# Later lags and a new order of the parts in the software pipeline of a graph layer

### Which function is being tuned?

```python
n = layernorm(x)                                   # (128, 128, 128)
h = layernorm(n) * gamma + beta
conv = (adj @ h) @ W_rel + b_rel + h @ W_root
x1 = x + n + relu(conv)
y = layernorm(x1)
scores = y @ Wg.T + bg                             # 8 experts
top, idx = top_k(scores, 2); p = softmax(top)
out = x1 + sum_k p[k] * (relu(y @ W1[idx[k]].T + b1[idx[k]]) @ W2[idx[k]].T + b2[idx[k]])
```

### What does the change do?

The whole pipeline of stage A is one step longer. Forming x1 and all that follows it for a group comes one step later, and the order of the parts within a step changes on DVE, ACT and PE. On PE the transposition of n moves from the step before to the step of its own group, and the products `rel` and `root` become one part. The work on each group and its instructions are the same. Stage B is untouched.

```diff
-        A_LAG = 3
+        A_LAG = 4
@@ POOL
-                if runs(t, c, 3, GROUPS):
-                    scatter(t, c - 3)
+                if runs(t, c, 4, GROUPS):
+                    scatter(t, c - 4)
@@ ACT, step
+                if runs(t, c, 1, GROUPS):
+                    rel_out(t, c - 1)
                 if runs(t, c, 0, GROUPS):
                     hT_out(t, c)
+                if c == 0:
+                    skip_x(t, c)
                 if runs(t, c, -1, GROUPS):
                     norm_x(t, c + 1)
+                if runs(t, c, 2, GROUPS):
+                    x1T_out(t, c - 2)
+                if c >= 0 and runs(t, c, -1, GROUPS):
                     skip_x(t, c + 1)
-                if runs(t, c, 1, GROUPS):
-                    x1T_out(t, c - 1)
-                if runs(t, c, 0, GROUPS):
-                    rel_out(t, c)
-                x_too, y_too = runs(t, c, -2, GROUPS), runs(t, c, 1, GROUPS)
+                x_too, y_too = runs(t, c, -2, GROUPS), runs(t, c, 2, GROUPS)
                 if x_too or y_too:
                     roots(t, c, x_too, y_too)
@@ DVE, step (start-up parts cut)
+                if not first:
+                    now(x_stats, -2)
                 if x_too or y_too:
                     recip(t, c, x_too, y_too)
-                now(codes, 3)
+                now(x1, 2)
                 if x_too or y_too:
                     shifts(t, c, x_too, y_too)
-                now(buckets, 3)
-                now(x_stats, -2)
-                now(place, 3)
                 if y_too:
                     score_mul(t, c)
-                now(place_int, 3)
+                now(y_stats, 2)
                 if y_too:
                     score_add(t, c)
-                now(x1, 1)
+                    meta_norm(t, c)
                 now(x_aggr, -2)
-                now(y_stats, 1)
-                now(top, 2)
-                now(y_aggr, 1)
-                now(find, 2)
-                if y_too:
-                    meta_norm(t, c)
+                now(top, 3)
+                now(y_aggr, 2)
+                now(find, 3)
+                now(place, 4)
                 if x_next or y_now:
                     vars_(t, c, x_next, y_now)
-                now(meta_gate, 2)
+                now(meta_gate, 3)
+                now(place_int, 4)
+                now(codes, 3)
+                now(buckets, 3)
@@ PE, step
-                now(rank_after, 4)
+                now(turn_n, 0)
+                now(conv, 1)
+                now(rank_after, 5)
+                now(rank, 4)
                 now(turn_x1, 2)
-                now(root, 1)
-                now(gate, 2)
-                now(conv, 1)
-                now(rank, 3)
-                now(rel, 0)
+                now(rel_root, 0)
-                now(turn_n, -1)
+                now(gate, 2)
```

More of the change, by code:

```diff
@@ L679, in step @@
             def step(t, c):
+                if runs(t, c, 1, GROUPS):
+                    rel_out(t, c - 1)
                 if runs(t, c, 0, GROUPS):
-                    if c == 0:
+                    if isinstance(t, int) and c == 0:
                         act.wait_ge(norm_loaded, 16 * 2)
                     hT_out(t, c)
+                if c == 0:
+                    skip_x(t, c)
                 if runs(t, c, -1, GROUPS):
                     norm_x(t, c + 1)
+                if runs(t, c, 2, GROUPS):
+                    x1T_out(t, c - 2)
+                if c >= 0 and runs(t, c, -1, GROUPS):
                     skip_x(t, c + 1)
-                if runs(t, c, 1, GROUPS):
-                    x1T_out(t, c - 1)
-                if runs(t, c, 0, GROUPS):
-                    rel_out(t, c)
-                x_too, y_too = runs(t, c, -2, GROUPS), runs(t, c, 1, GROUPS)
+                x_too, y_too = runs(t, c, -2, GROUPS), runs(t, c, 2, GROUPS)
                 if x_too or y_too:
@@ L795, in vars_ @@
                 if y_too:
-                    dve.wait_ge(ymv_done, i)
+                    dve.wait_ge(ymv_done, i - 1)
                 at_least(dve, root_ready, i + 2)
@@ L834, in score_mul @@
                 i = num(t, c)
-                dve.wait_ge(gate_done, i - 1)
+                dve.wait_ge(gate_done, i - 2)
                 nc.vector.tensor_tensor(score_m[:, :, :], ps_gate[:, 0:GB * E].rearrange("p (b e) -> p b e", b=GB),
@@ L839, in score_add @@
             def score_add(t, c):
-                dve.wait_ge(scored, num(t, c) - 1)
+                dve.wait_ge(scored, num(t, c) - 2)
                 nc.vector.tensor_tensor(score[:, :, :], score_m[:, :, :], b_gate_s[:, :].unsqueeze(1).to_broadcast([P, GB, E]),
@@ L844, in meta_norm @@
             def meta_norm(t, c):
-                i, r = num(t, c), (c - 2) % RING
+                i, r = num(t, c), (c - 3) % RING
                 dve.wait_ge(scale_ready, i + 2)
@@ L912, in now @@
                         part(t, c - lag)
-                x_too, y_too = runs(t, c, -1, GROUPS), runs(t, c, 2, GROUPS)
-                x_next, y_now = runs(t, c, -2, GROUPS), runs(t, c, 1, GROUPS)
+                x_too, y_too = runs(t, c, -1, GROUPS), runs(t, c, 3, GROUPS)
+                x_next, y_now = runs(t, c, -2, GROUPS), runs(t, c, 2, GROUPS)
+                first = c <= 1
+                if not first:
+                    now(x_stats, -2)
                 if x_too or y_too:
                     recip(t, c, x_too, y_too)
-                now(codes, 3)
+                now(x1, 2)
                 if x_too or y_too:
                     shifts(t, c, x_too, y_too)
-                now(buckets, 3)
-                now(x_stats, -2)
-                if c == 0:
+                if first:
+                    now(x_stats, -2)
+                if c == -1:
+                    split_bias()
+                if y_too:
+                    score_mul(t, c)
+                if isinstance(t, int) and c == 0:
                     dve.wait_ge(rows_picked, 3)
@@ L928, in step @@
                     nc.vector.tensor_copy(b_rel3[:, :, :], b_sum[:, :].unsqueeze(1).to_broadcast([P, GB, P])).then_inc(bias_ready, 1)
-                now(place, 3)
-                if y_too:
-                    score_mul(t, c)
-                now(place_int, 3)
+                    dve.wait_ge(gate_mean_done, 1)
+                    nc.vector.tensor_tensor(w_gate_c[:, :], w_gate_s[:, :], ps_gate[:, 0:E], ALU.add).then_inc(gate_w_ready, 1)
+                now(y_stats, 2)
                 if y_too:
                     score_add(t, c)
-                now(x1, 1)
+                    meta_norm(t, c)
                 now(x_aggr, -2)
-                now(y_stats, 1)
-                now(top, 2)
-                now(y_aggr, 1)
-                now(find, 2)
-                if y_too:
-                    meta_norm(t, c)
+                now(top, 3)
+                now(y_aggr, 2)
+                now(find, 3)
+                now(place, 4)
                 if x_next or y_now:
                     vars_(t, c, x_next, y_now)
-                now(meta_gate, 2)
[L946 to L951, removed]
+                now(meta_gate, 3)
+                now(place_int, 4)
+                now(codes, 3)
+                now(buckets, 3)
             run_a(dve, step)
@@ L1234, in turn_n, with rel_root @@
                 last.then_inc(nT_done, 1)
-            def rel(t, c):
+            def rel_root(t, c):
                 g, p = num(t, c), c % 2
@@ L1244, in rel @@
                 last.then_inc(rel_done, 1)
-            def root(t, c):
-                g, p = num(t, c), c % 2
                 at_least(pe, x1_ready, g - 1)
```

### Where does the old version spend its time?

The page is one execution under the profiler, slowest core; times in us unless marked ns, Lnnn a source line. Parts: engine busy times, 40 slices in busy tenths (PEclk is TensorE's granted clock), DMA queues, the critical chain, the costliest instruction groups (busy, mean ns, idle before and its releaser), DMA issues.

```text
span 751.1 us, 24866 instructions
## 1 busy us (share of the span) xinstructions
PE 719.6 (96%) x6283; PEld 694.5 (92%) x6299; DVE 630.6 (84%) x3834; ACT 440.1 (59%) x1476; POOL 448.4 (60%) x556
## 2 busy tenths in 40 slices
PE   8999999997599999999999999999999999999995
PEld 5999999997299999999999999999999999999994
DVE  6999999998878888888888888888888888877663
ACT  6999999995044444444444444444444444445884
POOL 4377777766645555555555555555566767654875
PEclk8999999999699999999999999999999999999998
DMA  5455555531422413133153432534652325361563
GB/s 160 128 152 153 150 152 150 153 106 53 136 69 84 119 36 99 39 100 98 36 170 109 144 113 88 161 99 133 196 175 66 98 63 165 113 219 42 99 129 29
DMA packets 46356, 86.02 MB, mean 115 GB/s; under 512 B 11024, under 2 KB 14864, under 8 KB 46272
## 3 DMA queue, kind: packets, MB, share of 16 engines
q1 hardware_dynamic: 29232, 55.47, 25.0%
q0 software_dynamic: 17040, 29.60, 14.2%
HBM read 183.28 MB, written 18.94 MB: 269 GB/s over the span
## 4 chain that ended last, share of the span: by engine, by line
PE 73%; DVE 20%; issue 2%; ACT 1%; DMA 1%; POOL 1%; POOLq 0%; ACTq 0%; DVEq 0%
PE bank L1342 18%; PE bank L1319 18%; PE bank L1327 15%; PE bank L1351 15%; PE bank L1305 3%; DVE xstat L766 3%; DVE ystat L781 3%; DVE rows_s L830 3%; DVE which L860 2%; DVE mv L774 1%; DVE top L853 1%; DVE mv L788 1%; DVE coef L810 1%; DVE placed L889 1%; DMA routed_rows<-rows_s,place_i 1%
## 5 line engine op out<-in xcount | busy, mean ns | idle before, releaser
L723 ACT ACTIVATE h_a<-bank,w1a 128x128 f32<-128x128 f32 x512 | 146.0, 368 | 247.5 <-PE bank L1319 247.5
L594 POOL DMA_INDIRECT out_rows<-y_s,xin x128 | 125.8, 983 | 160.6 <-DVE y_s L1143 153.3
L1151 DVE TENSOR_SCALAR h_b<-bank,w1b 128x128 f32<-128x128 f32 x512 | 144.1, 344 | 28.3 <-PE bank L1327 28.1
L561 POOL DMA_INDIRECT routed_rows<-rows_s,place_i x128 | 123.1, 962 | 61.3 <-issue 45.2
L577 POOL DMA_INDIRECT xin<-routed_rows,place_in x128 | 123.6, 966 | 44.9 <-issue 44.9
L1342 PE MATMUL bank<-w2a,h_a 128*128 128x128 f32 x1024 | 136.0, 276 | 1.8 <-issue 1.6
L1319 PE MATMUL bank<-xT,w1a 128*128 128x128 f32 x1024 | 136.2, 276 | 0.6 <-ACT xT L733 0.6
L1327 PE MATMUL bank<-xT,w1b 128*128 128x128 f32 x1024 | 136.0, 276 | 0.0
L1351 PE MATMUL bank<-w2b,h_b 128*128 128x128 f32 x1024 | 135.3, 275 | 0.0
L1342 PEld LDWEIGHTS bank<-w2a,h_a 128*128 128x128 f32 x1024 | 124.6, 192 | 3.1 <-issue 2.8
L1319 PEld LDWEIGHTS bank<-xT,w1a 128*128 128x128 f32 x1024 | 125.4, 193 | 0.8 <-ACT xT L733 0.8
(11 more groups left out here) (161 smaller groups left out, 1280.6 us busy)
## 6 DMA issues: line engine op xcount, KB each, us to landing
w2a<-in_w SPq DMA_DIRECT2D x128, 320.0 KB
w2b<-in_w SPq DMA_DIRECT2D x128, 320.0 KB
w1a<-in_w SPq DMA_DIRECT2D x128, 258.0 KB
w1b<-in_w SPq DMA_DIRECT2D x128, 258.0 KB
x_in<-in_x SPq DMA_DIRECT2D x32, 256.0 KB
adj_in<-in_adj SPq DMA_DIRECT2D x32, 256.0 KB, 2.8
w2x<-in_w SPq DMA_DIRECT2D x7, 320.0 KB, 3.2
routed_rows<-rows_s,place_i POOLq DMA_INDIRECT x128
```

The source lines that it names most:

```text
L561: pool.indirect_dma_start(out=routed, out_offset=bass.IndirectOffsetOnAxis(ap=place_i[:, r, b:b + 1], axis=0), in_=rows_s[:, r, b, :].bitc ...
L594: pool.indirect_dma_start(out=out, out_offset=bass.IndirectOffsetOnAxis(ap=xin[:, r, META_ID:META_ID + 1].bitcast(I32), axis=0), in_=y_s[: ...
L723: last = nc.scalar.activation(h_a[:, p, k * P:(k + 1) * P], ps_ha[p][:, k * P:(k + 1) * P], ACT.Relu, bias=b1[:, H + k:H + k + 1])
L1151: last = nc.vector.tensor_scalar(h_b[:, p, k * P:(k + 1) * P], ps_hb[p][:, k * P:(k + 1) * P], w1b_s[p][:, H + k:H + k + 1], 0.0, ALU.add, ...
```

### How long did it take before?

| | before |
|---|---|
| median of 3 runs | 752.83 us |
| the profiled execution | 752.83 us |
| its span | 751.1 us |
| PE busy | 719.6 us (96%) |
| DVE busy | 630.6 us (84%) |
| ACT busy | 440.1 us (59%) |
| POOL busy | 448.4 us (60%) |
| granted TensorE clock, mean | 0.981 |

### What was predicted before the run?

The prediction took DVE to bound stage A's steps, with ACT, PE and POOL close behind. From 752.8 us it took 5.5 for shorter steps and added 2.5 for the extra step, giving 749.8 us, range 746.3 to 755.0.

### Did it help?

Slower: a run takes 0.59% more time than it did.

The changed kernel takes 757.43 us (median of 10 runs) against 753.63 us for the kernel before (median of 10 runs next to it). The ratio is 1.0059 with a 95% interval of 1.0038 to 1.0080: slower by 0.6%, about 4.4 us (the two medians lie 3.8 us apart).

The account below looks back on a forecast made before the run.

Parts of the forecast that it names:

- DVE bounds a step, the other engines need 5.0 to 5.1 us, and the new order makes the step 5.13 us: Stage A's full steps: filling DVE's dependent chains cuts 5.32 us by 0.19 for some 30 steps, 5.5 us less.
- The scatters that follow don't change: End of stage A, behind the last place: POOL's scatters and stage B were left as they are, adding nothing to the sum.
- The extra step costs 2.5 us, as the steps at the end have little work: Stage A's pipeline, one step longer: the last x1 comes a DVE step after the last conv, adding 2.5 us.
- From the last x1 to the last place stays 8.3 us: End of stage A: the distance from the last group's x1 to its place was left at 8.3 us.
- The other side: Stage A: reordered rings between ACT, PE and DVE wait again, step 5.3 us, extra step 3 us; 756 us, slower chance 0.20.

### Why was the prediction wrong?

Main cause: stage A ends when POOL has issued its last scatter, and in the changed kernel that came 6.56 us later (205.26 instead of 198.70 us). The groups' places reach POOL later in the full steps (group 27: 177.84 instead of 171.62 us), and POOL, which needs 5.06 us for the four scatters of a group, can't catch up at the end. The longer pipeline alone has this price: one extra step of lag, with the old order kept, gave ratio 1.0054 (1.0035 to 1.0074), almost all of the 1.0059 (1.0038 to 1.0080) of the whole change, and put the last scatter 3.4 us later. In the single traces the new order cost another 3.2 us on top of the lag: it saved 2.4 us in 27 steps, and lost 1.6 us at the start, 3.0 us between x1 and place, and 1.0 us at the end. The ratios don't show this second part, so its size is less sure.

The sum in the profiled executions, at the last scatter, is: first x1 5.03 us later (16.99 to 22.02); 27 steps 1.81 us less (144.40 to 142.59); from x1 to place 3.00 us more (10.23 to 13.23, as the placing now comes late in the step); from the place of group 27 to the last scatter 0.34 us more. That makes 6.56 us. Everything behind the last scatter then took 552.4 us in both.

The prediction counted up to the last place, where it forecast 3.0 us less (5.5 us won in the steps, 2.5 lost by the extra one), and let the rest follow unchanged. The last place came 0.8 us later, and the last scatter 5.8 us later still. So two of its steps failed, one by 3.7 us and one by 5.8 us, and either alone would have turned the sign.

**DVE bounds a step, the other engines need 5.0 to 5.1 us, and the new order makes the step 5.13 us.** The first part was right. The third was mis-sized: 0.19 us less than 5.32 was forecast, and the median became 5.26 us, 0.07 less than 5.33, worth 1.8 us in 27 steps and not 5.5 in some 30. DVE was full in both (busy 52.77 and 52.85 of 53.3 us), which leaves it no room for a step much under 5.2 us. The gaps of 0.10 to 0.15 us that the prediction wanted to fill were partly the throughput of those operations: behind the reciprocal the next operation still starts 0.13 us later in the changed kernel, though it doesn't need its result. And the new order opened other gaps: `hot` starts 0.18 us behind the small operation `code` whose result it needs, where before it stood behind operations that it didn't need and started 0.07 us after the last of them. With the two placing operations moved forward in the step the same instructions took 5.345 us a step, and the kernel 1.0095 (1.0063 to 1.0127). The 5.04 us given for PE was also low by the profile's own count: PE was busy 51.78 of 53.3 us before, 5.2 us a step, though the ends of its matmuls are modelled.

**The scatters that follow don't change.** This was the larger miss, by what it leaves out. From the last place to the last scatter it took 14.1 us instead of 8.4. The other engines did gain 5.4 us at the end: from the place of group 27 to that of group 31 it is 13.3 us instead of 18.7, of which 2.5 us come from shorter steps and 2.9 us from places that follow their x1 sooner. But from the place of group 27 to the last scatter it takes 27.4 against 27.1 us. POOL issues its last 20 scatters one after the other (25.6 us from the start of the first to the start of the last, with two slow ones), and places that are ready earlier wait in its queue. The 5.4 us bought nothing. In the kernel before, the queue was already there, 15 scatters without a pause at its end. Where only the last placing operation was put a step later in that kernel, the time from last place to last scatter grew from 8.4 to 12.9 us and the ratio was 1.0075 (1.0052 to 1.0098), though that edit also made the steps longer. With the two placing operations moved forward in the changed kernel, the last place came 3.9 us later and the last scatter only 1.2 us. In all seven kernels tried it is 26.3 to 28.0 us from the place of group 27 to the last scatter.

**The extra step costs 2.5 us, as the steps at the end have little work.** At the last x1, where the prediction counted, this held: the first x1 came 5.03 us later, and the last four steps took 18.4 instead of 20.9 us. No row gave the 2.5, so some luck is in it. With the lag alone, in the old order, the first x1 came 3.5 us later, the last x1 3.5 and the last scatter 3.4 us, and the time rose by 0.54%, 4.1 us. The new order added to the start: ACT formed the first group's skip (x with its skip term) late and DVE's second reciprocal waited 2.57 us for it. With that one operation back in its old place the first x1 came 1.5 us and the last scatter 1.84 us earlier, and the ratio fell to 1.0007 (0.9985 to 1.0029). Stage A accounts for about half of that fall.

**From the last x1 to the last place stays 8.3 us.** It held at the end (8.15 us after, 8.06 before, from start to start), and misled: in the full steps, which decide, the distance grew from 10.2 to 13.2 us.

**The other side.** The prediction's way to a slower kernel (steps stay at 5.3 us, the extra step costs 3 us, 756 us) was near in time, yet by another route: the steps did improve, and POOL's queue isn't in it.

On POOL the Trainium skill says in DMA: Bandwidth & Descriptors, section "Issuing engine by pattern", that indirect transfers are issued from GPSIMD. This trace agrees: all 128 scatters of stage A stand on POOL, so no other engine took a share of the queue.

Left open: no run made POOL's scatters cheaper, so how much of the 5.4 us would come back with a faster scatter was not tried; that the queue ends stage A is read from the traces. And the changed kernel with its first skip put back has the extra step too, with a last scatter 4.7 us later than before, but its ratio of 1.0007 lies clearly below the 1.0054 of the lag alone. So the time doesn't follow the last scatter microsecond for microsecond.

### What carries over to other kernels?

A software pipeline pays for a deeper lag once, when it fills, and the price can be most of a step (here 3.5 us with a step of 5.3 us); a shorter step must win that back over the few steps there are, 32 in this kernel. Before counting on short steps at the end, look for the engine with the steady queue: if it needs nearly a whole step for each group (5.06 of 5.26 us on POOL), only the time at which its full-rate input arrives counts. And follow one group through the whole pipeline, from load to last use, as the order inside a step can delay it (3.0 us here) while every engine is as busy as before.

### What did the runs show that wasn't expected?

- The order of small dependent operations on DVE sets the step's length though DVE shows almost no wait. Small operations of some 0.16 us start 0.07 us apart when they don't need each other. `hot` starts 0.18 us behind `code`, whose result it needs, and where the sum of the scores came to stand right behind their product, it started 0.22 us after it. Moving one reduction raised the median step from 5.33 to 5.51 us, moving two operations from 5.26 to 5.345 us. The Trainium skill, in VectorE: DVE Perf Modes, section "The DRAIN you can't avoid", reports eight copies that took the same time with a semaphore after each and with one at the end. The trace here differs for short operations, where waiting for the operation just before costs 0.18 instead of 0.07 us, and the measurement decides.
- Scatters can take longer while other transfers are issued: two of the changed kernel's took 1.67 and 1.71 us instead of 0.96, while SyncE issued the first weight loads of stage B. The timeline (SPq is SyncE's queue):

```profile
198.56 0.36 SPq L422 DMA_DIRECT2D w1a<-in_w  x1
...
198.74 1.67 POOL L561 DMA_INDIRECT routed_rows<-rows_s,place_i  x1 [0.30 <-issue]
...
200.72 1.71 POOL L561 DMA_INDIRECT routed_rows<-rows_s,place_i  x1 [0.30 <-issue]
```

  Each of the seven traces has one or two such scatters of 1.33 to 1.71 us there. That the loads are the cause is a guess from the coincidence; no run took them away.
- From the last scatter to the end of the span it took 550.3 to 556.1 us in the seven profiled executions, although no edit touched stage B. Much of this lies in its first microseconds, where TensorE's granted clock differed. These are the 8 us from 8 us behind the last scatter on, in the kernel before, in the changed kernel and with the lag alone (span, then busy us and instructions of PE, weight loads, DVE, ACT, POOL, then the granted clock, where 1.00 is 2.4 GHz and 0.50 is 1.2 GHz). In the 4 us ahead of them PE was busy 2.3 us in each of the three, at clock 1.00:

```profile
206.70:214.70 8.00, 7.37 (x50) 7.17 (x51) 5.14 (x27) 4.15 (x17) 2.83 (x3) 0.79 0.37 115
```

```profile
213.26:221.26 8.00, 6.97 (x60) 6.79 (x61) 4.70 (x26) 4.40 (x18) 3.03 (x4) 1.00 0.38 117
```

```profile
210.06:218.06 8.00, 5.33 (x25) 5.04 (x26) 4.06 (x16) 3.11 (x12) 4.55 (x5) 0.57 0.17 44
```

  The first tile of stage B reached its `half_y` 15.4, 14.2 and 18.1 us behind the last scatter. So of the 7.1 us that the lag alone cost in its profiled execution only 3.4 lie in stage A, and the equal 552.4 us of the other two are partly a coincidence: the changed kernel won 1.2 us here and lost it later. Whether a kernel always gets the clock that its one trace shows isn't known, so for a few microseconds the ratios decide.
